# An attention and expert block on one core: the bound of the values made between input blocks 1 and 2, and maxima of two neighbouring banks taken by one operation

## The chip, the core and the metric

The kernel runs on one core of a Trainium2 chip. The metric is device time in microseconds (us), the median of several runs. In the profile PE is the matrix engine (TensorE), PEld its weight loads, DVE is VectorE, ACT is ScalarE, POOL is GpSimd and SP is the engine that issues the DMAs.

## What is computed

Everything is float32, for 2048 positions of width 128. One row of condition gives the shifts, scales and gates (`mod`). The first half is causal attention with 16 heads of width 64, the second a set of 8 gated experts.

```python
h = layernorm(x) * (1 + ca) + sa
q, k, v = split(h @ w_qkv + b_qkv)            # 16 heads, rope on q and k
scores = q @ k.T / sqrt(192) + alibi          # causal
x = x + ga * (softmax(scores) @ v @ w_out + b_out)
h = layernorm(x) * (1 + cb) + sb
x = x + gb * sum_e(gate_e(h) * (relu(h @ W1_e + b1_e) @ W2_e + b2_e))
```

## The kernel before

Each engine runs its own instruction list in order, and the lists wait for each other through counting semaphores. All placing is written out by hand.

**Setup.** The input comes in four blocks of 512 rows. For each block VectorE makes mean and deviation (L527, L534) and scales the rows (`first_scale`, L541 and L543); TensorE turns the block (four transposes, L1142), and ScalarE writes it out, modulated, as `hTh` and `qk` (L913, L915). `hTl` is what rounding left over: block 0 by VectorE (L708), blocks 1 to 3 by GpSimd (L1060). The weights of the values, `wv_f`, are split by ScalarE (L920) and GpSimd (L1053, `wv_lo`).

**The bound.** The values of all heads are kept as float16 pairs, scaled by a bound on their size. VectorE makes the bound of one row from the modulation (L565 to L570, `spread_row`) and the absolute weights `wv_abs` (L574, mark "bound"). TensorE multiplies the two (`bound_values`, L1279, two products of 512 columns, each seen as two records) into `psV`. VectorE takes the maximum of the 1024 columns (L710) and makes the scale from it (L711, L712, mark "scale"). Only then may TensorE start the 16 value steps (L1303 to L1305): its queue is 16 transposes, the bound, the projection of block 0 (`project`, L1150 to L1152), then the steps. In a value step ScalarE writes the high part (L933) and VectorE the low part (L724); rope (L583, L586) and, from step 7, the first head's maxima lie between.

**Slots.** Then follow 16 slots, one for each head h, each of 18 pair steps p. In a slot the scores of head h are exponentiated and weighed, the row maxima of head h+1 are taken, and head h+3 is projected. TensorE scores a bank for the maxima (`max_bank`, L1174, 512 columns, a mask L1179 on the diagonal), scores a pair for the exponentials (`score`, L1198 and L1201) and weighs (`weigh`, L1228 to L1232). ScalarE exponentiates (L874, L875). The low parts of the exponentials (L481) are mostly GpSimd's. VectorE has the maxima (L607), the low parts of q and k (L597), rope and the normalising (L627, L634).

**The ring of banks.** The maxima of a head are 34 entries m = 0 to 33, one bank each; 28 are a single 512-column product, the other six are two narrower ones. They use three PSUM banks in turn (`NR = 3`), so TensorE may score entry m+3 only when VectorE has reduced entry m; that wait (`ring_free`) stands at the weight load of the product. The entries per step are

```python
_new = [("max", m) for m in range(NM) if m * MAX_TO // NM == _p]   # p=8: 21 22 23, p=9: 24 25 26, p=10: 27 28, p=11: 29 30 31
```

The step p = 11 also projects a block of head h+3 in the same ring. In the setup, value steps 7 to 17 take the entries of the first head three at a time (the last step four).

## Time and profile before

| what | us |
|---|---|
| three runs | 1051.83, 1053.55, 1054.58 |
| median | 1053.55 |
| the profiled execution, its device time | 1052.14 |
| its span, first to last instruction | 1050.3 |
| setup up to the first value step | 28.5 |
| value steps and the first head's maxima | 28.5 to 92 |
| one slot | 45.6 |
| after the slots (projection, experts) | from about 810 |

Spans and stretches are of the profiled execution. "Idle before" in a row is what the engine stood still ahead of it, with the instruction that ended the wait. A row with a count covers several like instructions, from the start of the first to the end of the last.

### The profile page before, as it was taken

To read this page: it belongs to the slowest core of one execution; us is meant where nothing else is said; L and a number is where in the kernel's file an instruction comes from. 1 tells how busy PE (TensorE), PEld (TensorE's weight loads), DVE (VectorE), ACT (ScalarE), POOL (GpSimd) and SP (SyncE) were. 2 spreads that over 40 slices of the span, in tenths; PEclk is the share of its full clock that TensorE was granted. 3 is DMA by queue.
4 is the path that set the end of the run, shared out by engine and by line. 5 is a ranking of instruction groups with operands and counts; after the bars stand their busy time and mean duration, and the time that the engine had idled before them with its cause. 6 is when DMAs were issued, how large, how long until landed. Compare 5 with 4: busy or idle time off the path is not lost.

```text
span 1050.3 us, 26710 instructions
## 1 busy us (share of the span) xinstructions
PE 1001.6 (95%) x10372; PEld 788.4 (75%) x10372; DVE 911.0 (87%) x1544; ACT 790.9 (75%) x992; POOL 744.0 (71%) x623
## 2 busy tenths in 40 slices
PE   4798999999999999999999999999999989999997
PEld 2465787877778877787877778787887857878776
DVE  7795999999999999999999999997857668888887
ACT  4575777877777787877778777877788678878885
POOL 3686898989889898989989899898878680000000
PEclk9996999999999999999999999999999999999999
DMA  8498162634537153453715445272830533134100
GB/s 216 167 278 178 30 151 43 137 85 84 125 59 152 41 129 94 75 129 66 141 48 121 107 62 141 55 137 50 216 124 29 212 90 73 26 66 67 24 11 11
DMA packets 141072, 106.37 MB, mean 101 GB/s; under 512 B 112361, under 2 KB 116978, under 8 KB 140178
## 3 DMA queue, kind: packets, MB, share of 16 engines
q1 hardware_dynamic: 140946, 104.67, 42.8%
q8 instruction: 82, 1.34, 0.5%
q14 instruction: 44, 0.36, 0.1%
HBM read 36.28 MB, written 17.89 MB: 52 GB/s over the span
## 4 chain that ended last, share of the span: by engine, by line
PE 39%; POOL 31%; issue 19%; DVE 7%; ACT 3%; DMA 1%; POOLq 0%; SPq 0%; DVEq 0%; ACTq 0%
POOL prob_lo L481 26%; PE psB L1174 5%; PE psA L1198 4%; PE psA L1201 4%; POOL qk L1010 4%; PE psA L1410 3%; PE psB L1426 3%; PE psB L1428 3%; PE psA L1412 3%; PE psA L1411 3%; PE psB L1427 3%; PE psB L1228 2%; DVE mxp L607 2%; PE psB L1230 2%; PE psB L1232 2%
## 5 line engine op out<-in xcount | busy, mean ns | idle before, releaser
L481 POOL TENSOR_TENSOR prob_lo<-prob,prob_hi 128x512 f16<-128x512 f32 x468 | 551.7, 1202 | 63.7 <-ACT prob L875 59.5
L874 ACT ACTIVATE prob_hi<-psA 128x1024 f16<-128x1024 f32 (+1 forms) x288 | 281.7, 978 | 153.9 <-PE psA L1201 83.8
L607 DVE TENSOR_REDUCE mxp<-psB 128x1 f32<-128x512 f32 (+3 forms) x640 | 347.8, 600 | 23.2 <-PE psB L1179 11.3
L875 ACT ACTIVATE prob<-psA 128x1024 f32<-128x1024 f32 (+1 forms) x288 | 280.9, 975 | 0.0
L1198 PE MATMUL psA<-Qx,Kx 69*128 69x512 f32 (+3 forms) x640 | 240.8, 381 | 2.7 <-ACT prob L875 1.9
L1228 PEld LDWEIGHTS psB<-v,prob_hi 128*128 128x128 f16 x2176 | 200.2, 96 | 57.5 <-issue 27.7
L1228 PE MATMUL psB<-v,prob_hi 128*128 128x65 f16 x2176 | 234.2, 193 | 8.2 <-POOL prob_lo L481 6.5
L1230 PE MATMUL psB<-v,prob_hi 128*128 128x64 f16 x2176 | 233.1, 195 | 0.0
L1232 PE MATMUL psB<-v,prob_lo 128*128 128x65 f16 x2176 | 231.5, 191 | 0.0
L1201 PE MATMUL psA<-Ql,Kl 128*128 128x512 f32 (+3 forms) x640 | 230.0, 369 | 0.0
L1174 PE MATMUL psB<-Kx,Qx 68*128 68x512 f32 (+3 forms) x640 | 207.1, 413 | 2.1 <-DVE mxp L607 0.6
L1232 PEld LDWEIGHTS psB<-v,prob_lo 128*128 128x128 f16 x2176 | 203.0, 99 | 0.0
L1230 PEld LDWEIGHTS psB<-v,prob_hi 128*128 128x128 f16 x2176 | 202.3, 97 | 0.0
L1201 PEld LDWEIGHTS psA<-Ql,Kl 128*128 128x128 f32 x640 | 123.2, 193 | 18.3
L1198 PEld LDWEIGHTS psA<-Qx,Kx 69*128 69x128 f32 x640 | 122.5, 191 | 18.5 <-ACT prob L875 2.3
L1174 PEld LDWEIGHTS psB<-Kx,Qx 68*128 68x128 f32 x640 | 105.3, 193 | 29.0 <-DVE mxp L607 27.2
L481 DVE TENSOR_TENSOR prob_lo<-prob,prob_hi 128x512 f16<-128x512 f32 (+1 forms) x108 | 104.6, 982 | 20.2 <-ACT prob L875 17.8
L967 ACT ACTIVATE qk_parts<-psA,b_sb 128x512 fp32r<-128x512 f32 x128 | 87.9, 689 | 25.5 <-PE psB L1428 25.5
L1010 POOL TENSOR_TENSOR qk<-qk,rope_sin 128x512 f32<-128x512 f32 x56 | 90.7, 1620 | 23.1 <-DVE rope_sin L586 21.5
L794 DVE TENSOR_TENSOR qk_parts<-prob,qk_parts 128x512 fp32r<-128x512 f32 x128 | 86.0, 702 | 12.0 <-ACT qk_parts L967 10.9
L586 DVE SCALAR_TENSOR_TENSOR rope_sin<-psB,bqk_sb,cs 64x512 f32<-64x512 f32 x112 | 84.0, 750 | 3.6
L961 ACT ACTIVATE prob<-psA,b_sb 128x512 f32<-128x512 f32 x96 | 66.2, 689 | 5.4 <-PE psA L1412 5.4
(188 smaller groups left out, 1442.1 us busy)
## 6 DMA issues: line engine op xcount, KB each, us to landing
Kl<-qk_parts SPq DMA_DIRECT2D x128, 128.0 KB, 2.9
Ql<-qk_parts SPq DMA_DIRECT2D x64, 192.0 KB, 3.3
Kx<-qk_parts SPq DMA_DIRECT2D x64, 128.0 KB
v<-v_scratch SPq DMA_DIRECT2D x32, 256.0 KB, 5.7
att_scratch<-att SPq DMA_DIRECT2D x14, 512.0 KB, 4.2
Qx<-qk_parts SPq DMA_DIRECT2D x32, 192.0 KB
v_scratch<-prob_hi SPq DMA_DIRECT2D x16, 256.0 KB, 2.5
v_scratch<-prob_lo SPq DMA_DIRECT2D x16, 256.0 KB, 2.7
```

Of the source, the lines that this page charges most:

```text
L481: engine.tensor_tensor(strip(prob_lo, h, j), prob[:, j % (2 * NP), c0:c1], strip(prob_hi, h, j), ALU.subtract).then_inc(s_pl[low_by(h, j)], 1)
L607: red = dve.tensor_reduce(mxp[:, qt, k0 // TB:k0 // TB + 1], ring(k)[:, col:col + w], AX.X, ALU.max)
L874: act.activation(prob_hi[:, 2 * n:2 * n + 2, :].rearrange("p a b -> p (a b)")[:, c0:c1], scores, ACT.Exp)
L875: act.activation(prob[:, 2 * (p % NP):2 * (p % NP) + 2, :].rearrange("p a b -> p (a b)")[:, c0:c1], scores, ACT.Exp).then_inc(s_exp, 1)
L967: act.activation(hidden(qk_hi, q), unit_bank(q), ACT.Relu, bias=b1_sb[:, q % NQ:q % NQ + 1]).then_inc(s_hh, 1)
L1010: pool.tensor_tensor(qk[:, t], qk[:, t], rope_sin[:, b % 2, :], ALU.add).then_inc(s_qk, 1)
L1174: mm = pe.matmul(ring(k)[:, col:col + w], Qx[0:KA, g.par, qt * P:(qt + 1) * P], Kx[0:KA, g.par, k0:k0 + w], start=first, stop=True, skip_g ...
L1198: pe.matmul(o, Kx[0:KM, h.par, k], Qx[0:KM, h.par, q0:q0 + w], start=first, stop=False, skip_group_check=True)
L1201: mm = pe.matmul(o, Kl[:, h.par, k], Ql[:, h.par, q0:q0 + w], start=False, stop=True, skip_group_check=True)
L1228: pe.matmul(o, hi, v[:, 0:VW], start=(kt == 0 and t == 0), stop=False, skip_group_check=True)
L1230: pe.matmul(o[:, 0:DH], hi, v[:, VW:VW + DH], start=False, stop=False, skip_group_check=True)
L1232: mm = pe.matmul(o, lo, v[:, 0:VW], start=False, stop=(kt == TPB * b + min(t, 2)), skip_group_check=True)
```

## The change

The absolute weights are made by VectorE ahead of the scaling of blocks 2 and 3, and TensorE multiplies for the bound ahead of the transposes of block 2. The maxima: where two entries m and m+1 stand in one pair step, in neighbouring banks, are both single products of 512 columns, and write places of `mxp` that are one or four apart, one `tensor_reduce` over 2x512 columns takes both. It waits until both are scored and frees both banks at once. The pairs of a head are (3,4), (9,10), (16,17), (19,20), (21,22), (24,25), (27,28) and (30,31): 8 operations in place of 16.

```diff
--- before.py
+++ after.py
@@ -87,6 +87,24 @@
     RING_AT.append(list(range(len(RING), len(RING) + len(_new))))
     RING += _new
 assert len(RING) % NR == 0 and NPAIR % NP == 0
+
+
+
+
+def reductions():
+    m = 0
+    while m < NM:
+        n, step = 1, 0
+        if m + 1 < NM and (m + 1) % NR and any({m, m + 1} <= set(entries) for entries in RING_AT) and \
+                len(MAXES[m]) == len(MAXES[m + 1]) == 1:
+            (qt, k0, _, _, _), (next_qt, next_k0, _, _, _) = MAXES[m][0], MAXES[m + 1][0]
+            step = (next_qt - qt) * NB + (next_k0 - k0) // TB
+            n = 2 if step in (1, NB) else 1
+        yield m, n, step
+        m += n
+
+
+REDUCTIONS = list(reductions())
 
 
 def ring_before(k, projecting, projected):
@@ -568,10 +586,10 @@
             link(dve.tensor_tensor(ccol[:, 3:4], modc[:, 0:1], ccol[:, 3:4], ALU.max))
             link(dve.scalar_tensor_tensor(bound, bound, math.sqrt(D), ccol[:, 3:4], ALU.mult, ALU.add))
             link(dve.tensor_scalar(spread_row, ones[:], bound, None, ALU.mult))
+            dve.wait_ge(s_ld_wv, 16)
+            link(dve.scalar_tensor_tensor(wv_abs, wv_f, -1.0, wv_f, ALU.mult, ALU.max), "bound")
             first_scale(2)
             first_scale(3)
-            dve.wait_ge(s_ld_wv, 16)
-            link(dve.scalar_tensor_tensor(wv_abs, wv_f, -1.0, wv_f, ALU.mult, ALU.max), "bound")
 
             def rope(g, b, bank):
                 t = slice(b * TB, (b + 1) * TB)
@@ -597,15 +615,25 @@
                 dve.tensor_tensor(qk_parts[g.par][:, 1, t], qk[:, t], qk_parts[g.par][:, 0, t],
                                   ALU.subtract).then_inc(s_lo, 1)
 
-            def reduce_bank(g, k):
-                m = RING[k][1]
-                wait(dve, s_mm, g.count(NM, m + 1))
-                if m == 0:
-
-                    wait(dve, s_m, g.count(1, 0))
-                for qt, k0, w, col, _ in MAXES[m]:
-                    red = dve.tensor_reduce(mxp[:, qt, k0 // TB:k0 // TB + 1], ring(k)[:, col:col + w], AX.X, ALU.max)
-                red.then_inc(s_red, 1)
+            def reduce_banks(g, entries):
+
+                at = {RING[k][1]: k for k in entries if RING[k][0] == "max"}
+                for m, n, step in REDUCTIONS:
+                    if m not in at:
+                        continue
+                    bank = 1 + at[m] % NR
+                    wait(dve, s_mm, g.count(NM, m + n))
+                    if m == 0:
+                        wait(dve, s_m, g.count(1, 0))
+                    if n > 1:
+                        qt, k0, _, _, _ = MAXES[m][0]
+                        kb = k0 // TB
+                        to = mxp[:, qt:qt + n, kb] if step == NB else mxp[:, qt, kb:kb + n]
+                        red = dve.tensor_reduce(to, psB[:, bank:bank + n, :], AX.X, ALU.max)
+                    else:
+                        for qt, k0, w, col, _ in MAXES[m]:
+                            red = dve.tensor_reduce(mxp[:, qt, k0 // TB:k0 // TB + 1], psB[:, bank, col:col + w], AX.X, ALU.max)
+                    red.then_inc(s_red, n)
 
             def maxima(g):
                 wait(dve, s_red, g.count(NM, NM))
@@ -679,11 +707,11 @@
                         for b in range(NB - 1):
                             if BLOCK_END[b] // 2 + (not PARTED[BLOCK_END[b] // 2]) == p:
                                 normalise(h, b)
-                    for k in RING_AT[p] if index(h) or p >= AHEAD else ():
+                    if maximum and (index(h) or p >= AHEAD):
+                        reduce_banks(h.plus(1), RING_AT[p])
+                    for k in RING_AT[p]:
                         kind, n = RING[k]
-                        if kind == "max" and maximum:
-                            reduce_bank(h.plus(1), k)
-                        elif kind == "turn" and maximum:
+                        if kind == "turn" and maximum:
                             negate(h.plus(1), k)
                         elif kind == "proj" and projecting:
                             rope(h.plus(3), n, ring(k))
@@ -726,14 +754,12 @@
                                              ALU.subtract).then_inc(s_vcopy_v, 1)
                 for g, b in at_step(FIRST_ROPE_AT, step):
                     rope(first, b, psB[:, (b + 2) % NB, :])
-                for e in firsts(step):
-                    reduce_bank(first, e)
+                reduce_banks(first, firsts(step))
             maxima(first)
 
             negate(first, RING.index(("turn", 0)))
             for p in range(AHEAD):
-                for k in RING_AT[p]:
-                    reduce_bank(first.plus(1), k)
+                reduce_banks(first.plus(1), RING_AT[p])
             for j in (0, 1):
                 if low_by(first, j) == 0:
                     weights_low(dve, first, j)
@@ -1136,7 +1162,16 @@
             pe.matmul(psJ[:, 1, 0:D], spread_row, w_mod[:, 2 * D:3 * D],
                       start=True, stop=True).then_inc(s_p0, 1)
             pe.wait_ge(s_ld_masks, 32)
+            def bound_values():
+                pe.wait_ge(s_v0, mark["bound"])
+                for c in range(2):
+                    mm = pe.matmul(psV[:, c, :], spread_row, wv_abs[:, c * TB:(c + 1) * TB],
+                                   start=True, stop=True)
+                mm.then_inc(s_bd, 1)
+
             for b in range(NB):
+                if b == 2:
+                    bound_values()
                 pe.wait_ge(s_v0, mark["xn", b])
                 for t in range(TPB * b, TPB * (b + 1)):
                     mm = pe.transpose(psA[:, b, (t % TPB) * P:(t % TPB + 1) * P],
@@ -1273,15 +1308,7 @@
                         score(h.plus(1), p)
 
 
-            def bound_values():
-                pe.wait_ge(s_v0, mark["bound"])
-                for c in range(2):
-                    mm = pe.matmul(psV[:, c, :], spread_row, wv_abs[:, c * TB:(c + 1) * TB],
-                                   start=True, stop=True)
-                mm.then_inc(s_bd, 1)
-
             first = Head(0, 0)
-            bound_values()
             pe.wait_ge(s_v0, mark["hTl"])
             project(first, 0, psB[:, 2, :])
             pe.wait_ge(s_wvh, 1)
```

In VectorE's queue at the bound, before and then after (L574 and L590 are `wv_abs`, L541/L543 and L559/L561 the scaling of a block, L708 and L736 `hTl`):

```order
L570 TENSOR_SCALAR rope_sin<-ones,ccol 128x128
L541 RECIPROCAL rstd<-rstd 128x4
L543 TENSOR_SCALAR qk<-xt,mv,rstd 128x128 x4
L541 RECIPROCAL rstd<-rstd 128x4
L543 TENSOR_SCALAR qk<-xt,mv,rstd 128x128 x4
L574 SCALAR_TENSOR_TENSOR att<-att 128x1024
L708 TENSOR_TENSOR hTl<-qk,hTh 128x512
```

```order
L588 TENSOR_SCALAR rope_sin<-ones,ccol 128x128
L590 SCALAR_TENSOR_TENSOR att<-att 128x1024
L559 RECIPROCAL rstd<-rstd 128x4
L561 TENSOR_SCALAR qk<-xt,mv,rstd 128x128 x4
L559 RECIPROCAL rstd<-rstd 128x4
L561 TENSOR_SCALAR qk<-xt,mv,rstd 128x128 x4
L736 TENSOR_TENSOR hTl<-qk,hTh 128x512
```

The absolute weights moved ahead of two blocks' scaling.

In TensorE's queue at the same place, before and then after (L1142 and L1177 are transposes, L1279 and L1168 the bound, L1150 and L1185 the projection of block 0):

```order
L1136 MATMUL psB<-prob,rope_sin 128x128
L1142 MATMUL psA<-eye,qk 128x128 x16
L1279 MATMUL psB<-att,rope_sin 128x512 x2
L1150 MATMUL psB<-hTh,wh 128x512
L1151 MATMUL psB<-hTh,wl 128x512
L1152 MATMUL psB<-hTl,wh 128x512
```

```order
L1162 MATMUL psB<-prob,rope_sin 128x128
L1177 MATMUL psA<-eye,qk 128x128 x8
L1168 MATMUL psB<-att,rope_sin 128x512 x2
L1177 MATMUL psA<-eye,qk 128x128 x8
L1185 MATMUL psB<-hTh,wh 128x512
L1186 MATMUL psB<-hTh,wl 128x512
L1187 MATMUL psB<-hTl,wh 128x512
```

The bound's products stand between the second and third block's transposes, and no longer just ahead of the projection.

In VectorE's queue in a slot, pair steps 6 to 10, before and then after (L607 the maxima before, L632 a pair and L635 a single one after; L597 and L615 are `low_block`, L481 and L499 `weights_low`):

```order
L597 TENSOR_TENSOR qk_parts<-qk,qk_parts 128x512
L607 TENSOR_REDUCE mxp<-psB 128x1 x2
L481 TENSOR_TENSOR prob_lo<-prob,prob_hi 128x512
L607 TENSOR_REDUCE mxp<-psB 128x1 x3
L597 TENSOR_TENSOR qk_parts<-qk,qk_parts 128x512
L607 TENSOR_REDUCE mxp<-psB 128x1 x3
L627 RECIPROCAL rden<-psB 128x4
L634 TENSOR_TENSOR att<-psB,rden 128x4x64
L607 TENSOR_REDUCE mxp<-psB 128x1 x5
```

```order
L615 TENSOR_TENSOR qk_parts<-qk,qk_parts 128x512
L632 TENSOR_REDUCE mxp<-psB 128x2
L499 TENSOR_TENSOR prob_lo<-prob,prob_hi 128x512
L632 TENSOR_REDUCE mxp<-psB 128x2
L635 TENSOR_REDUCE mxp<-psB 128x1
L615 TENSOR_TENSOR qk_parts<-qk,qk_parts 128x512
L632 TENSOR_REDUCE mxp<-psB 128x2
L635 TENSOR_REDUCE mxp<-psB 128x1
L655 RECIPROCAL rden<-psB 128x4
L662 TENSOR_TENSOR att<-psB,rden 128x4x64
L632 TENSOR_REDUCE mxp<-psB 128x2
```

Everything but the reductions keeps its place; two reductions became one at four places here.

## Rows read from the trace of the kernel before

**Rows 1.** The page, busy time of each engine over the span
```profile
PE 1001.6 (95%) x10372; PEld 788.4 (75%) x10372; DVE 911.0 (87%) x1544; ACT 790.9 (75%) x992; POOL 744.0 (71%) x623
```

**Rows 2.** Windows: one head's 45.6 us in the slots; columns are window, length, busy per engine, clock, DMA share, GB/s
```profile
186.30:231.90 45.60, 45.16 (x577) 36.02 (x573) 42.98 (x74) 35.21 (x42) 41.67 (x36) 1.00 0.44 97
```

**Rows 3.** Waits of one head (418 to 463.6 us): total us, times, longest us
```profile
PEld psB L1174 <- DVE mxp L607: 1.3, 5, 0.4
...
PEld psB L1228 <- POOL prob_lo L481: 1.5, 4, 0.6
```

**Rows 4.** Timeline of the setup, VectorE: start us, us, engine, line, count, idle before
```profile
16.65 0.39 DVE L570 TENSOR_SCALAR rope_sin<-ones,ccol 128x128 f32<-128x128 f32 x1
...
17.29 3.14 DVE L543 TENSOR_SCALAR qk<-xt,mv,rstd 128x128 f32<-128x128 f32 x4
...
17.55 2.37 DVE L543 TENSOR_SCALAR qk<-xt,mv,rstd 128x128 f32<-128x128 f32 x1
...
21.58 1.22 DVE L574 SCALAR_TENSOR_TENSOR att<-att 128x1024 f32<-128x1024 f32 x1
...
26.66 1.22 DVE L710 TENSOR_REDUCE vscale<-psB 128x1 f32<-128x1024 f32 x1 [3.14 <-PE psB L1279]
```

**Rows 5.** The same stretch, TensorE and GpSimd
```profile
17.44 2.38 POOL L1053 TENSOR_TENSOR Kl<-att,Kl 128x1024 fp32r<-128x1024 f32 x1 [0.49 <-ACT Kl L920]
...
20.48 2.35 PE L1142 MATMUL psA<-eye,qk 128*128 128x128 f32 x8 [3.53 <-DVE qk L543]
...
22.86 3.70 PE L1279 MATMUL psB<-att,rope_sin 128*128 128x512 f32 x4
...
25.65 1.14 PE L1150 MATMUL psB<-hTh,wh 128*128 128x512 f32 x1
...
26.62 0.39 PE L1151 MATMUL psB<-hTh,wl 128*128 128x512 f32 x1
...
26.85 0.40 PE L1152 MATMUL psB<-hTl,wh 128*128 128x512 f32 x1
...
28.53 0.47 PE L1303 MATMUL psA<-Kl,hTh 128*128 128x512 f32 x1 [1.29 <-DVE vscale L712]
```

**Rows 6.** Timeline, end of the first head's maxima in the setup, VectorE
```profile
82.40 3.08 DVE L607 TENSOR_REDUCE mxp<-psB 128x1 f32<-128x512 f32 x5 [0.60 <-PE psB L1174]
```

**Rows 7.** Timeline of a later head, pair steps 9 to 11, VectorE
```profile
440.76 1.61 DVE L597 TENSOR_TENSOR qk_parts<-qk,qk_parts 128x512 fp32r<-128x512 f32 x1
...
442.29 1.87 DVE L607 TENSOR_REDUCE mxp<-psB 128x1 f32<-128x512 f32 x3
...
444.63 3.07 DVE L607 TENSOR_REDUCE mxp<-psB 128x1 f32<-128x512 f32 x5
```

**Rows 8.** The same stretch: GpSimd, TensorE's weight loads, TensorE, the exponentials
```profile
440.66 1.15 POOL L481 TENSOR_TENSOR prob_lo<-prob,prob_hi 128x512 f16<-128x512 f32 x1
...
443.62 0.19 PEld L1174 LDWEIGHTS psB<-Kx,Qx 68*128 68x128 f32 x1 [0.34 <-DVE mxp L607]
...
445.96 0.19 PEld L1174 LDWEIGHTS psB<-Kx,Qx 68*128 68x128 f32 x1 [0.41 <-DVE mxp L607]
...
443.12 1.00 PE L1174 MATMUL psB<-Kx,Qx 68*128 68x512 f32 x2
...
446.30 0.23 PE L1179 MATMUL psB<-maskq,eye 128*128 128x128 bf16 x1
...
445.08 1.02 ACT L874 ACTIVATE prob_hi<-psA 128x1024 f16<-128x1024 f32 x1 [0.76 <-PE psA L1201]
...
450.51 1.16 POOL L481 TENSOR_TENSOR prob_lo<-prob,prob_hi 128x512 f16<-128x512 f32 x1 [1.14 <-ACT prob L875]
```

**Rows 9.** Line view of L597: duration ns min/median/max, first and last start
```profile
L597 DVE TENSOR_TENSOR qk_parts<-qk,qk_parts x56: 679/1364/1610, 113.1 to 724.1; 128x512 fp32r<-128x512 f32 x56
```

**Rows 10.** Windows at TensorE's lower clock, columns as in rows 2
```profile
39.90:43.40 3.50, 2.86 (x6) 1.78 (x6) 3.40 (x4) 1.63 (x2) 2.46 (x3) 0.51 0.38 150
...
81.00:101.40 20.40, 17.07 (x54) 11.53 (x53) 10.43 (x21) 8.44 (x10) 11.44 (x10) 0.50 0.87 177
```

## Prediction

> **What bounds the kernel now.** I read the page first, then the windows of one head, the waits of that head, and then two places in the timeline row by row. The page has TensorE busy for 95% of the span and VectorE for 87% [rows 1]. In a slot it is closer: of 45.6 us TensorE has 45.16, VectorE 42.98 and GpSimd 41.67 [rows 2]. So a slot is bound by TensorE with two engines close behind, and what counts is where TensorE still waits. The waits of a head name two places worth more than a us at its loads: 1.5 us for the low parts of GpSimd, and 1.3 us (5 times) for a reduced bank of maxima [rows 3]. Most of these last hide under the products already running.
>
> Two facts about the slot matter for the pairs. First, TensorE is held by the ring only late in a head: the load for m=28 starts at 443.62 after 0.34 of idle, that for m=31 at 445.96 after 0.41 [rows 8]. Second, VectorE is itself held there. Its L597 starts at 440.76, 0.10 behind a GpSimd operation that runs from 440.66 to 441.81, and ends at 442.37, which is 0.56 behind that one's end [rows 7, 8]. Undisturbed it takes 0.68, in the median 1.36 [rows 9]. So it stands still until GpSimd is done, and what VectorE gains ahead of it is lost at it.
>
> The setup is a chain of its own. The first value step starts at 28.53, right behind VectorE's scale, which stands behind the maximum at 26.66, which waited 3.14 us for the bound's products from 22.86 to 26.56, which stand behind the transposes from 20.48 and `wv_abs` from 21.58 [rows 4, 5].
>
> **The bound, moved.** Nothing is added or removed. `spread_row` is ready at 17.04 and `wv_abs` takes 1.22 [rows 4]: it runs from 17.07 to 18.29. TensorE is idle from 16.95 to 20.48 (3.53 us [rows 5]), so the products run from 18.35 for 3.70 us, to 22.05. Behind `wv_abs` stand the blocks 2 and 3. Before, the four operations of block 2 took 3.14 us, one of them 2.37, beside GpSimd's L1053 from 17.44 to 19.82 [rows 4, 5]; the other three share the remaining 0.8, so four undisturbed take about 1.1. Now `wv_abs` comes first by 0.37 us. Either the two run side by side and block 2 ends at about 20.8, or GpSimd is put off to 18.3 and ends at 20.7 and block 2 at 21.6; I take the later. Block 3 then ends at about 22.9. TensorE, free at 22.05, turns block 2 until 23.2 and block 3 until 24.3 (2.35 us for both before). VectorE makes `hTl` (0.7) by 23.6, takes the maximum from then on, and as 1.9 us lie between the start of the maximum and the first value step (26.66 to 28.53), the scale would let that step start at 25.5. TensorE's projection from 24.3 lasts until 26.1 at the pace of the first of it (25.65 to 26.62, then two at 0.39 [rows 5]) and a little slower, so the first value step starts at 26.1, not at 28.53: **2.4 us gained**. The scale is then 0.6 us ahead of need; next late is TensorE's own queue. What stands behind passes it on: each value step needs the ones before it from ScalarE and VectorE, and both wait for TensorE at the first.
>
> The Trainium skill (SBUF — State Buffer, Who interferes with whom) says that a VectorE operation with two SBUF inputs excludes a GpSimd operation that reads SBUF, and the earlier one keeps the ports for its whole length. `wv_abs` is such an operation, which makes the later of my two cases the likely one; by the earlier the first value step would still start behind the projection, at 26.1. The trace agrees in the slots, where L597 ends 0.56 behind GpSimd's operation [rows 7, 8].
>
> **The pairs, what they save.** A reduction of 512 columns takes 0.68 and follows the last at 0.595: three take 1.87, five 3.07 [rows 7]. No pair is in the trace. Its nearest row is the maximum over 1024 columns, 1.22 [rows 4], so a pair takes 1.215 where two take 1.275: 0.06 us saved. The bounds are 0 (nothing but columns counts, each pair 1.275) and 0.12 (both fixed parts gone). 16 heads have 8 each, 128 pairs, 7.7 us of VectorE. But VectorE isn't the bound, and at L597 it waits for GpSimd.
>
> **What they cost.** The first bank of a pair comes free 0.54 us later, the second 0.06 earlier. At most pairs TensorE comes later than that. Not at (24,25) and (27,28). Before, VectorE reduces m=24 from 442.29 and m=25 until 443.56; TensorE starts m=27 at 443.12, not held, and m=28 waits until 443.62 [rows 7, 8]. A held load is followed by the next product 0.34 later (445.96 to 446.30 [rows 8]), others by 0.23 (26.62 to 26.85 [rows 5]). Before, the product behind m=28 starts at 443.62 + 0.34 = 443.96. After, the pair ends at 443.50; m=27 is held until 443.55, m=28 follows at 443.89, the next at 444.12: 0.16 later. The pair (27,28) starts 0.06 earlier than the 444.63 of before, at 444.57 (m=28 is scored by 444.4), and ends at 445.79 where m=28 ended at 445.91. Now m=30 is held, until 445.84, m=31 follows at 446.18, and the next at 446.41, where it was 446.30: **0.11 us a head**. The same sum with a pair of 1.275 gives 0.23, with one of 1.155 about 0. The ways on from there lead through TensorE: ScalarE's exponentials wait for its scores (0.76 at 445.08), GpSimd for them (1.14 at 450.51) [rows 8]. So I let 0.11 pass whole, for the 15 heads whose maxima are taken in slots: **1.65 us lost**.
>
> **The pairs in the setup.** From step 8 on the first head has the same pairs. Where VectorE sets the pace, five of them give 0.06 each back, and one that ends on the step's last bank costs 0.17 (0.34 - 0.23 + 0.12 less 0.06): **0.1 gained**. At the end, TensorE is at its lower clock, 0.50 of full and so 1.2 GHz [rows 10], and VectorE waits for it (0.60 idle at 82.40 [rows 6]). Pair (27,28) then starts 0.43 later, for m=28, and saves 0.06, and (30,31) releases m=33 later in turn: **0.5 lost**.
>
> **The sum.** -2.4 + 1.65 - 0.1 + 0.5 = -0.35. Against the profiled execution's own 1052.14 this is 1051.8. That one lies 1.4 below the median of the runs, 1053.55; on the median the sum gives **1053.2**.
>
> **The rivals.** *(A) The pairs cost nothing in the slots*, since a pair is shorter than 1.215 or GpSimd's 0.9 or so of slack per head takes the 0.11 in. For it: TensorE still waits 1.5 us a head for GpSimd [rows 3]. Against it: GpSimd there waits for ScalarE and that for TensorE [rows 8]. Time: 1053.2 - 1.65 - 1.2 (0.08 a head more off) = 1050.3. Chance 0.15.
>
> *(B) L597 gets ahead of GpSimd.* It comes 0.10 behind; pair (21,22) brings it 0.06 nearer. From 0.10 saved on, VectorE would go first, would end L597 at 441.4, and have (24,25) done 1 us earlier. No load would be held: 0.3 at m=28 (443.96 against 443.12 + 0.34 + 0.23) and, by the same sum, 0.25 at m=31 come back, against the 0.11 lost. 14 heads have this L597: 14 x 0.65 = 9.1, and the time is 1044. For it: the order of the two hangs on 0.04 us. Against it: the 1.22 of the long maximum. Chance 0.08. This is how the page cited above would have it come out once VectorE is first: GpSimd would then wait, for 0.6.
>
> *(C) Slower.* The banks held longer cost their whole stall: 0.43 at m=27 and 0.29 at m=30 (445.55 to 445.84), 0.72 in all, if VectorE has no backlog there that the old order paid for anyway. That decides as soon as the next waits aren't VectorE's own. 15 x 0.72 = 10.8 in place of 1.65: 1062.4. With half of it 1057. For it: TensorE has 0.4 us idle per slot. Against it: before, m=28 and m=31 were held as well. Chance 0.12, most of it for the half.
>
> *(D) The moved bound gives nothing*: blocks 2 and 3 come 1.6 later through TensorE, and the first value step waits for ScalarE's modulated blocks or GpSimd's split of the weights. Both are ready by 26.1 and 20.7 by the sum above. Or a later stretch takes it back. Time: 1055.6. Chance 0.1.
>
> The forecast has 0.55. Beside all of these TensorE's clock moves the setup. It was at half from 39.9 to 43.4 and from 81.0 to 101.4 [rows 10], each behind a stretch with idle times of 1 to 2 us on TensorE. The first costs about 1.2 us (2.9 us for six products where 5 x 0.23 and 0.4 would do); the second is six times as long, and part of it is VectorE's time in any case. The three runs lie 2.75 us apart. A shift of 2.4 us can move either, both ways.
>
> **Range and chances.** The forecast alone is good for 1051 to 1055.5. With A, D and the half of C it is **1048.5 to 1057**, which leaves out B and the whole of C. A measurement of this kernel tells about 0.3%, 3.2 us, from no change. Faster by more: B, most of A, a little of the forecast: 0.24. Slower by more: C and a piece of D: 0.14. Within: 0.62.
>
> **What would show it.** The setup: `wv_abs` at 17.1, the bound's products from 18.4, first value step near 26.1. If it starts at 28, D holds. The pairs: their duration against 1.215. The ring: loads for m=27 and m=30 held for 0.4 and 0.3, and the distance of two heads 45.7 us, not 45.6. L597: if its median falls from 1.36 towards 0.68, B holds. The forecast is wrong if the order of GpSimd and VectorE turns anywhere in a head, for that is paid 14 times; or if the clock's low stretches come or go.

## The result, and the profile after

| | median of 15 runs, us | lowest to highest |
|---|---|---|
| before, beside the changed kernel | 1054.81 | 1051.50 to 1056.57 |
| changed | 1056.98 | 1054.97 to 1061.38 |

The ratio is 1.0031, with a 95% interval of 1.0018 to 1.0044: the change makes the kernel 0.3% slower, where 1053.2 us, a little faster or the same, had been predicted. The profiled execution took 1056.74 us (span 1055.0), 4.6 more than the one of before. That one lay 2.7 us below the median of its 15 runs, this one 0.2 below, so the two traces differ by 2.4 us more than the medians.

The page, and the window of one head (columns as in [rows 2]):

```profile
PE 999.1 (95%) x10372; PEld 790.1 (75%) x10372; DVE 918.8 (87%) x1416; ACT 790.9 (75%) x992; POOL 740.0 (70%) x623
```

```profile
186.52:232.46 45.94, 45.16 (x577) 36.24 (x573) 43.76 (x66) 35.28 (x42) 41.30 (x36) 1.00 0.45 97
```

Against [rows 1, 2] TensorE's busy time in a head is the same to the hundredth, 45.16, and the head is 0.34 longer. VectorE has 128 instructions less and is busy 7.8 us longer, though its reductions became shorter: its other operations take longer. Most of that turns out not to matter, as the experiments show.

The setup after, VectorE, then GpSimd and TensorE (L590 is `wv_abs`, L738 to L740 the maximum and the scale, L1168 the bound's products, L1330 the first value step), which answer to [rows 4, 5]:

```profile
17.07 1.23 DVE L590 SCALAR_TENSOR_TENSOR att<-att 128x1024 f32<-128x1024 f32 x1
...
23.23 1.22 DVE L738 TENSOR_REDUCE vscale<-psB 128x1 f32<-128x1024 f32 x1
...
24.68 0.16 DVE L740 RECIPROCAL vscale<-vscale 128x1 f32<-128x1 f32 x1
```

```profile
17.45 3.06 POOL L1079 TENSOR_TENSOR Kl<-att,Kl 128x1024 fp32r<-128x1024 f32 x1 [0.49 <-ACT Kl L946]
...
18.36 3.78 PE L1168 MATMUL psB<-att,rope_sin 128*128 128x512 f32 x4 [1.40 <-DVE att L590]
21.93 1.51 PE L1177 MATMUL psA<-eye,qk 128*128 128x128 f32 x8
23.25 0.49 PE L1185 MATMUL psB<-hTh,wh 128*128 128x512 f32 x1
...
25.10 0.47 PE L1330 MATMUL psA<-Kl,hTh 128*128 128x512 f32 x1 [0.89 <-DVE vscale L740]
```

The first value step starts 3.43 us earlier (28.53 before). The slots are where the time goes. VectorE, pair steps 9 to 12 of one head (L632 is a pair, L635 a single reduction, L640 the maxima over all blocks, L615 `low_block`), and TensorE's weight loads and GpSimd in the same stretch, which answer to [rows 7, 8]:

```profile
442.52 1.67 DVE L615 TENSOR_TENSOR qk_parts<-qk,qk_parts 128x512 fp32r<-128x512 f32 x1
444.11 1.21 DVE L632 TENSOR_REDUCE mxp<-psB 128x2 f32<-128x1024 f32 x1
...
446.39 1.22 DVE L632 TENSOR_REDUCE mxp<-psB 128x2 f32<-128x1024 f32 x1
447.79 0.69 DVE L635 TENSOR_REDUCE mxp<-psB 128x1 f32<-128x512 f32 x1 [0.18 <-PE psB L1209]
448.56 1.22 DVE L632 TENSOR_REDUCE mxp<-psB 128x2 f32<-128x1024 f32 x1
449.71 0.74 DVE L601 SCALAR_TENSOR_TENSOR qk<-psB,bqk_sb,cs 128x512 f32<-128x512 f32 x1
...
453.49 0.22 DVE L640 TENSOR_REDUCE mx<-mxp 128x16 f32<-128x64 f32 x1
453.63 1.80 DVE L615 TENSOR_TENSOR qk_parts<-qk,qk_parts 128x512 fp32r<-128x512 f32 x1
```

```profile
445.38 0.30 PEld L1209 LDWEIGHTS psB<-Kx,Qx 68*128 68x128 f32 x2 [0.35 <-DVE mxp L632]
...
447.65 0.30 PEld L1209 LDWEIGHTS psB<-Kx,Qx 68*128 68x128 f32 x2 [0.22 <-DVE mxp L632]
...
453.60 1.28 POOL L1036 TENSOR_TENSOR qk<-qk,rope_sin 128x512 f32<-128x512 f32 x1
```

The loads for m=27 (445.38) and m=30 (447.65) are held, as predicted. New is what VectorE does: before, m=27 to m=31 were one row of 3.07 from 444.63 [rows 7]; from its start to the start of rope (447.62) were 2.99 us. Now it is 3.32 us from 446.39 to 449.71: VectorE waits for m=29, and (30,31) starts 0.77 after m=29, where single ones follow at 0.595. Then it runs into L640 with nothing but the 0.03 us between some of its operations, as before, so all 0.33 arrive there. And the `low_block` (L615) behind L640 now starts 0.03 us behind GpSimd's L1036 and takes 1.80, where before it came first and took 0.68. This is called the turned order below.

Below, a kernel's head distance is measured from the maxima (L612 before, L640 after) of the third head to those of the fourteenth, over 11; before it is 45.63, after 45.96 (two rows each):

```profile
177.59 0.22 DVE L612 TENSOR_REDUCE mx<-mxp 128x16 f32<-128x64 f32 x1
...
679.53 0.22 DVE L612 TENSOR_REDUCE mx<-mxp 128x16 f32<-128x64 f32 x1
```

```profile
177.81 0.22 DVE L640 TENSOR_REDUCE mx<-mxp 128x16 f32<-128x64 f32 x1
...
683.33 0.22 DVE L640 TENSOR_REDUCE mx<-mxp 128x16 f32<-128x64 f32 x1
```

### The profile page after: what moved, and what is told of

Read it like the earlier page. It is cut to its first block, busy times and chain, and to the rows that moved or that the text cites. A ratio compares the mean times of both kernels' runs of the same rounds, so it can differ in the third digit from the quotient of the medians.

```text
span 1055.0 us, 26710 instructions
## 1 busy us (share of the span) xinstructions
PE 999.1 (95%) x10372; PEld 790.1 (75%) x10372; DVE 918.8 (87%) x1416; ACT 790.9 (75%) x992; POOL 740.0 (70%) x623
## 4 chain that ended last, share of the span: by engine, by line
PE 43%; POOL 27%; issue 18%; DVE 5%; ACT 3%; DMA 2%; SPq 1%; POOLq 0%; DVEq 0%; ACTq 0%
POOL prob_lo L499 22%; PE psB L1209 7%; PE psA L1233 5%; PE psA L1236 5%; POOL qk L1036 3%; PE psA L1437 3%; PE psB L1453 3%; PE psB L1263 3%; PE psA L1438 3%; PE psB L1455 2%; PE psA L1439 2%; PE psB L1454 2%; PE psB L1265 2%; PE psB L1267 2%; DVE mxp L632 1%
## 5 line engine op out<-in xcount | busy, mean ns | idle before, releaser
L499 POOL TENSOR_TENSOR prob_lo<-prob,prob_hi 128x512 f16<-128x512 f32 x468 | 552.7, 1205 | 72.3 <-ACT prob L901 68.8
L635 DVE TENSOR_REDUCE mxp<-psB 128x1 f32<-128x512 f32 (+3 forms) x384 | 193.5, 548 | 25.7 <-PE psB L1209 12.3
L1209 PE MATMUL psB<-Kx,Qx 68*128 68x512 f32 (+3 forms) x640 | 202.5, 411 | 7.8 <-DVE mxp L632 7.0
L632 DVE TENSOR_REDUCE mxp<-psB 128x2 f32<-128x1024 f32 x128 | 155.6, 1215 | 6.7 <-PE psB L1209 3.4
L499 DVE TENSOR_TENSOR prob_lo<-prob,prob_hi 128x512 f16<-128x512 f32 (+1 forms) x108 | 103.5, 971 | 19.8 <-ACT prob L901 17.4
L993 ACT ACTIVATE qk_parts<-psA,b_sb 128x512 fp32r<-128x512 f32 x128 | 87.9, 689 | 25.5 <-PE psB L1455 25.5
L1036 POOL TENSOR_TENSOR qk<-qk,rope_sin 128x512 f32<-128x512 f32 x56 | 85.2, 1521 | 23.1 <-DVE rope_sin L604 23.0
```

The source lines that it names most:

```text
L499: engine.tensor_tensor(strip(prob_lo, h, j), prob[:, j % (2 * NP), c0:c1], strip(prob_hi, h, j), ALU.subtract).then_inc(s_pl[low_by(h, j)], 1)
L632: red = dve.tensor_reduce(to, psB[:, bank:bank + n, :], AX.X, ALU.max)
L635: red = dve.tensor_reduce(mxp[:, qt, k0 // TB:k0 // TB + 1], psB[:, bank, col:col + w], AX.X, ALU.max)
L1036: pool.tensor_tensor(qk[:, t], qk[:, t], rope_sin[:, b % 2, :], ALU.add).then_inc(s_qk, 1)
L1209: mm = pe.matmul(ring(k)[:, col:col + w], Qx[0:KA, g.par, qt * P:(qt + 1) * P], Kx[0:KA, g.par, k0:k0 + w], start=first, stop=True, skip_g ...
```

## The experiments

Theory 1, formed on these traces, made the turned order of L615 and L1036 the main loss. It fell in the first four runs. Theory 2 took its place: a pair costs by waiting for its second bank and by freeing its first one late, and VectorE's end of the maxima sets the head. The table has all times, each beside its own runs of before, with the ratio's 95% interval and the head distance:

| kernel | median, before, us | ratio (95%) | head, us |
|---|---|---|---|
| changed | 1056.98, 1054.81 | 1.0031 (1.0018 to 1.0044) | 45.96 |
| bound alone | 1052.86, 1054.02 | 0.9988 (0.9971 to 1.0005) | 45.62 |
| the same again | 1051.60, 1054.05 | 0.9973 (0.9960 to 0.9986) | 45.64 |
| pairs alone | 1059.76, 1054.02 | 1.0059 (1.0038 to 1.0080) | 45.93 |
| changed, slots without (30,31) | 1056.60, 1054.02 | 1.0027 (1.0013 to 1.0041) | 45.78 |
| before, slots with (30,31) alone | 1056.54, 1054.02 | 1.0021 (1.0006 to 1.0035) | 45.82 |
| bound, pairs in slots only | 1056.78, 1054.65 | 1.0024 (1.0011 to 1.0038) | 45.97 |
| bound, pairs in setup only | 1054.47, 1054.05 | 1.0000 (0.9984 to 1.0015) | 45.64 |
| bound, slots without (24,25), (27,28), (30,31) | 1053.17, 1054.65 | 0.9985 (0.9971 to 0.9999) | 45.64 |
| bound, slots with (24,25) alone | 1055.01, 1053.69 | 1.0015 (1.0001 to 1.0029) | 45.77 |
| bound, slots with (27,28) alone | 1052.12, 1053.69 | 0.9990 (0.9974 to 1.0006) | 45.65 |
| bound, single, wait as pairs | 1054.88, 1054.65 | 1.0005 (0.9994 to 1.0017) | 45.82 |
| bound, single, freed as pairs | 1055.53, 1054.65 | 1.0015 (1.0002 to 1.0028) | 45.92 |
| bound, single, both | 1058.07, 1054.05 | 1.0041 (1.0024 to 1.0057) | 46.13 |
| bound, third low_block earlier | 1062.00, 1054.05 | 1.0071 (1.0052 to 1.0089) | 46.33 |

The traces show where a head is lost. Each head is laid against the maxima of the head before it (medians of the eleven heads of each trace). VectorE starts m=27 38.8 to 38.9 us behind them in every kernel of the table but the last, and rope to the next maxima takes 3.79 in all. What differs is the time from m=27 to rope:

| kernel | m=27 to rope, us |
|---|---|
| before; bound alone; pairs in setup only; slots without the three late pairs | 2.99 |
| with (27,28) alone | 3.01 |
| with (30,31) alone; single, wait as pairs | 3.15 |
| with (24,25) alone; without (30,31); single, freed as pairs | 3.20 |
| changed; pairs alone; pairs in slots only | 3.32 |
| single, both | 3.38 |
| third low_block earlier (m=27 at 39.1) | 3.42 |

**The bound alone.** The edit is the part of the diff on `wv_abs` and `bound_values`.

> The kernel before with the bound moved and no pair. Theory 1 (the bound's move gains in the setup and keeps it; all of the loss is the pairs'): first value step 3.4 us earlier, the first head's maxima 3 us earlier up to the last of them, heads 45.6 us apart as before, and the whole 2.5 to 3.5 us faster than before. Rival (the gain of the setup is taken back later in any case, by TensorE's clock or by waits of the first heads): head 2 starts no earlier than before, and the time is within 1 us of before.

Its first head's maxima are at 84.54 (87.58 before), the second's at 129.90 (131.97): 3.0 and 2.1 us earlier. The time is 1.2 us less, below the 2.5 expected, and can't be told from no change: the interval holds 1.

> The kernel with the bound alone once more, to see what of its trace is the kernel's and what the execution's. If the stretch of low clock at 728 to 732 us belongs to the execution: it is not there, or another one is, and the head distances are 45.62 again. If it belongs to the kernel: it is there again at 728 to 732 and costs 1.5 us.

Again the maxima are 2.9 and 1.8 us earlier at the first two heads; now the time is 2.45 us less, and the interval is clear of one. The stretch of low clock at 728 to 732 was there again, which by the expectation speaks for the kernel. Two traces don't show it, though: this one has the same idle times of TensorE ahead of the stretch as the trace of before, which has no fall there. What decides stays open (see "The clock").

**The pairs alone.** `wv_abs` goes back behind the scaling of blocks 2 and 3, and the products to their old place:

```diff
-                if b == 2:
-                    bound_values()
...
             first = Head(0, 0)
+            bound_values()
```

> The changed kernel with the bound at its old place. Theory 1: 0.31 us more for each of the 14 to 15 heads whose maxima are taken in slots, and 0.5 to 2 us more at the end of the first head's maxima: 5 to 6.5 us slower than before. Rival (the loss of the changed kernel comes from the moved bound, say by the stretches of TensorE's low clock that it shifts): within 2 us of before.

5.7 us slower, as Theory 1 had it: the loss is the pairs'. But the same trace is what felled its mechanism. Four heads in a row, VectorE (here too L640 is the maxima and L615 the fourth `low_block`):

```profile
271.25 0.22 DVE L640 TENSOR_REDUCE mx<-mxp 128x16 f32<-128x64 f32 x1
271.39 0.68 DVE L615 TENSOR_TENSOR qk_parts<-qk,qk_parts 128x512 fp32r<-128x512 f32 x1
...
317.15 0.22 DVE L640 TENSOR_REDUCE mx<-mxp 128x16 f32<-128x64 f32 x1
317.29 1.79 DVE L615 TENSOR_TENSOR qk_parts<-qk,qk_parts 128x512 fp32r<-128x512 f32 x1
...
363.09 0.22 DVE L640 TENSOR_REDUCE mx<-mxp 128x16 f32<-128x64 f32 x1
363.23 0.68 DVE L615 TENSOR_TENSOR qk_parts<-qk,qk_parts 128x512 fp32r<-128x512 f32 x1
...
409.01 0.22 DVE L640 TENSOR_REDUCE mx<-mxp 128x16 f32<-128x64 f32 x1
```

L615 takes 0.68 and 1.79 in turn, and the heads are 45.90, 45.94 and 45.92 apart. Of the 1.1 us that the turned order costs VectorE, 0.02 to 0.04 reach the next maxima.

**Choosing the pairs.** For this and the next runs `reduce_banks` takes some pairs apart, by a set of first entries for the first head's maxima and one for those in slots. The first such run has this edit:

```diff
+SETUP_APART, SLOT_APART = (), (30,)
...
-                for m, n, step in REDUCTIONS:
+                single = SLOT_APART if index(g) else SETUP_APART
+                for m, n, step in [r for m, n, step in REDUCTIONS
+                                   for r in ([(m, 1, 0), (m + 1, 1, 0)] if n > 1 and m in single else [(m, n, step)])]:
```

> The changed kernel, with m=30 and m=31 taken one by one in the slots; all other pairs, and all of the setup, stay. Theory 1 (the pair (30,31) waits for the later bank, makes VectorE 0.3 us late, and so turns the order of the fourth L615 of a head and GpSimd's L1036): L615 starts ahead of GpSimd again and takes 0.68 us in place of 1.79; heads 45.75 us apart, where the changed kernel has 45.94 and the one before 45.63; 2.5 to 3 us faster than the changed kernel. Rival (held banks alone, the order doesn't matter): L615 0.68 us too, but heads no less than 45.9 apart, since (24,25) and (27,28) hold TensorE as before.

L615 takes 0.68 again and the heads are 45.78 apart, as expected. The time fell by less than its interval (ratio 1.0027 against 1.0031), where 2.5 us had been expected; its 12 runs have a mean granted clock of 0.984, those of the changed kernel 0.986. In the profiled one TensorE's clock was at the lower level at 38 to 45, at 735 to 738 and at 851 to 854, none of which the trace of the changed kernel has.

The next takes before, and in its slots that one pair:

```diff
+SETUP_APART, SLOT_APART = (3, 9, 16, 19, 21, 24, 27, 30), (3, 9, 16, 19, 21, 24, 27)
```

> The kernel before with nothing changed but the pair (30,31) in the slots: no other pair, the bound at its old place. Theory 1: if this pair alone makes VectorE 0.1 us late or more (its fourth low_block stood 0.08 us ahead of GpSimd), the order turns and each head takes about 0.2 us more: 2.5 to 3.5 us slower than before. If it makes VectorE late by less than 0.08 us, the order stays and the time is that of before within 0.5 us. Rival (every pair costs a like share of the 0.31 us): 0.04 us a head, 0.6 us.

2.5 us slower, heads 0.19 longer, the order turned: the numbers of Theory 1, but not its cause, as the rows show. VectorE (L638 single, L635 the pair, L602 rope, L643 the maxima, L616 `low_block`):

```profile
446.95 1.88 DVE L638 TENSOR_REDUCE mxp<-psB 128x1 f32<-128x512 f32 x3
448.96 1.22 DVE L635 TENSOR_REDUCE mxp<-psB 128x2 f32<-128x1024 f32 x1
450.10 0.74 DVE L602 SCALAR_TENSOR_TENSOR qk<-psB,bqk_sb,cs 128x512 f32<-128x512 f32 x1
...
453.89 0.22 DVE L643 TENSOR_REDUCE mx<-mxp 128x16 f32<-128x64 f32 x1
454.02 1.75 DVE L616 TENSOR_TENSOR qk_parts<-qk,qk_parts 128x512 fp32r<-128x512 f32 x1
```

From 446.95 to rope are 3.15 us, where before it was 2.99 [rows 7]. The pair starts 2.01 after m=27; m=30 alone would have at 3 x 0.595 = 1.79. These 0.22 of waiting for m=31, less the 0.06 that a pair saves, are the 0.16 that rope is late. The head is 0.19 longer, so nearly all of its loss was there before L616 took its extra 1.07; the other 0.03 is about what the turned order gave above.

**Wait or release?** Both with single reductions throughout, so no operation is shorter. The first has only the pair's wait, at all eight pairs of a head in the slots (`LATER` are their first entries):

```diff
-                    wait(dve, s_mm, g.count(NM, m + n))
+                    both = index(g) > 0 and m in LATER
+                    wait(dve, s_mm, g.count(NM, m + n + both))
```

> The bound moved, all reductions one by one, but in the slots the first of each two of the eight pairs starts only when both banks are scored. It frees its bank as early as a single one does. This has the pair's wait and nothing of its late release. Theory 2: m=30 starts late for m=31, VectorE ends the head's maxima about 0.17 to 0.25 us later, heads 45.8 to 45.9 apart; the other waits cost nothing. Rival (the late release is what costs): heads 45.62 apart.

The second has only the late release:

```diff
-                    red.then_inc(s_red, n)
+                    if index(g) == 0 or m not in LATER:
+                        red.then_inc(s_red, n + (index(g) > 0 and m - 1 in LATER))
```

> The bound moved, all reductions one by one and each waiting for its own bank, but in the slots both banks of each of the eight pairs are freed at the end of the second. This has the pair's late release and nothing of its wait. Theory 2: (24,25) and (27,28) make TensorE late for m=27 and m=30, m=29 and m=31 come later to VectorE, heads 45.7 to 45.8 apart. Rival (the wait is all): heads 45.62 apart.

VectorE at m=27 to m=31 and at the fourth `low_block` (L617), in the first:

```profile
443.83 3.23 DVE L640 TENSOR_REDUCE mxp<-psB 128x1 f32<-128x512 f32 x5
...
450.90 1.76 DVE L617 TENSOR_TENSOR qk_parts<-qk,qk_parts 128x512 fp32r<-128x512 f32 x1
```

and in the second:

```profile
443.82 3.29 DVE L639 TENSOR_REDUCE mxp<-psB 128x1 f32<-128x512 f32 x5
...
450.96 0.68 DVE L617 TENSOR_TENSOR qk_parts<-qk,qk_parts 128x512 fp32r<-128x512 f32 x1
```

The wait costs 0.20 a head and turns the order; the release costs 0.29 (45.915 against 45.624), above the 0.08 to 0.18 expected, and does not turn it. Together they make 0.49, and the run with both, which comes next, 0.50. The five reductions last 0.16 and 0.22 longer than the 3.07 of [rows 7]. In the second m=27 itself starts 0.07 later than with the bound alone, behind banks freed late, which with 0.22 makes the 0.29. So both traits cost, and the turned order comes with the smaller of the two losses and not with the larger.

The third has both edits:

> The bound moved, all reductions one by one, but in the slots with both traits of a pair at each of the eight: the first waits until both banks are scored, and both are freed at the end of the second. Two single operations take 0.06 us more than a pair. Theory 2: heads 45.95 to 46.1 apart, at least as far as with pairs (45.94), the share above that being what the shorter operation saves. Rival (the 1024-column operation itself has a cost that single ones haven't): heads below 45.9 apart, nearer than with pairs.

The heads are 46.13 apart, 0.50 more than with the bound alone, and 0.17 more than with true pairs. That 0.17 is what the shorter operations give back: 8 x 0.06 = 0.48 are saved on VectorE, and a third of it reaches the head. The rival, a price of the long operation itself, fell.

**Which pairs?** With the bound moved, and the setup's maxima single:

```diff
+SETUP_APART, SLOT_APART = (3, 9, 16, 19, 21, 24, 27, 30), (24, 27, 30)
```

> The bound moved; the setup's maxima one by one; in the slots the pairs (3,4), (9,10), (16,17), (19,20) and (21,22) only. Theory 2: these five hold nothing that is waited for, so heads 45.60 to 45.65 us apart as with the bound alone, and the time is that of the bound alone within 0.5 us. Rival (every pair costs a like share, 0.04 us): heads 45.8 apart, 3 us slower than the bound alone. A gain over the bound alone is expected by neither, since L615 is held by GpSimd at the same moment.

The heads are 45.64 apart, and the ratio, 0.9985, lies between the two of the bound alone: five pairs in a slot neither cost nor give. Then (24,25) and (27,28), each alone:

> The bound moved and, in the slots, the pair (24,25) alone; all else one by one. The sum of the prediction: TensorE 0.16 us late behind m=28, so heads 45.7 to 45.78 apart. Theory 2: m=27 is held and comes late, but VectorE still has m=26, a reciprocal and a multiplication ahead of it, so it is not late and the heads are 45.62 to 45.66 apart; the 0.15 of the three pairs without (30,31) is then that of (27,28).

> The bound moved and, in the slots, the pair (27,28) alone; all else one by one. The sum of the prediction held this pair to cost nothing beyond what the one before it had cost, since m=31 is held in any case. Theory 2: m=30 is held for the pair's end and reaches VectorE late, so heads 45.65 to 45.75 apart. Rival (it alone is free): 45.62.

The loads held by the pair (24,25) and by the pair (27,28), in the first and in the second of these kernels, and VectorE's reductions behind:

```profile
441.47 0.30 PEld L1212 LDWEIGHTS psB<-Kx,Qx 68*128 68x128 f32 x2 [0.40 <-DVE mxp L635]
...
442.47 3.28 DVE L638 TENSOR_REDUCE mxp<-psB 128x1 f32<-128x512 f32 x5
```

```profile
443.32 0.30 PEld L1212 LDWEIGHTS psB<-Kx,Qx 68*128 68x128 f32 x2 [0.44 <-DVE mxp L635]
...
443.24 1.92 DVE L638 TENSOR_REDUCE mxp<-psB 128x1 f32<-128x512 f32 x3
```

(24,25) costs 0.15 a head: m=27 to m=31 take 3.28 instead of 3.07, since TensorE is late for m=29, and 0.06 of it the pair had saved before. (27,28) costs 0.03 or nothing, though its load is held as long (0.44 against 0.40). Theory 2 had it the other way round here. The prediction's sum had these two about right, 0.11 for both. With the 0.19 of (30,31) the three come to 0.37, and together they cost 0.33.

**The setup.** Pairs there only, then in the slots only; the first head's maxima are at 87.15 and 84.36, with the bound alone at 84.54, in the changed kernel at 86.94.

```diff
+SETUP_APART, SLOT_APART = (), (3, 9, 16, 19, 21, 24, 27, 30)
```

> The bound moved, pairs in the setup only (the first head's maxima); in the slots all reductions one by one. Theory 2 (wait and late release of a pair cost what they cost; in the setup's tail about 2.5 us of the first head's maxima, of which a us is caught up in the first slot): heads 45.62 apart, the first head's maxima done 2 to 2.6 us later than with the bound alone, and the whole 1 to 2 us slower than the bound alone. Rival (the pairs in the setup cost nothing in the end, since the first slot catches it up): the time of the bound alone within 0.3 us at the same mean clock.

```diff
+SETUP_APART, SLOT_APART = (3, 9, 16, 19, 21, 24, 27, 30), ()
```

> The changed kernel, with the first head's maxima in the setup taken one by one. Theory 2 (the pairs cost by what they make VectorE wait for and by what they free late, in the setup's tail as in the slots; the order of L615 and GpSimd is only a sign of it): the first head's last maximum starts 2 us earlier than in the changed kernel, heads stay 45.94 us apart, and the whole is 1.5 to 2 us faster than the changed kernel at the same mean clock. Rival (TensorE, at its low clock there, sets the tail whatever the pairs): less than 0.5 us.

VectorE at the end of the first head's maxima, in the changed kernel and with the bound alone (L607 single, L612 the maxima):

```profile
80.29 1.23 DVE L632 TENSOR_REDUCE mxp<-psB 128x2 f32<-128x1024 f32 x1 [1.54 <-PE psB L1209]
...
83.03 1.22 DVE L632 TENSOR_REDUCE mxp<-psB 128x2 f32<-128x1024 f32 x1 [0.92 <-PE psB L1214]
85.38 1.53 DVE L635 TENSOR_REDUCE mxp<-psB 128x1 f32<-128x384 f32 x4 [1.13 <-PE psB L1214]
86.94 0.22 DVE L640 TENSOR_REDUCE mx<-mxp 128x16 f32<-128x64 f32 x1
```

```profile
77.46 4.99 DVE L607 TENSOR_REDUCE mxp<-psB 128x1 f32<-128x512 f32 x8
82.98 1.53 DVE L607 TENSOR_REDUCE mxp<-psB 128x1 f32<-128x384 f32 x4 [0.53 <-PE psB L1188]
84.54 0.22 DVE L612 TENSOR_REDUCE mx<-mxp 128x16 f32<-128x64 f32 x1
```

With pairs VectorE and TensorE, at 1.2 GHz there, wait for each other by turns: 1.54, 0.92 and 1.13 us idle where single ones had 0.53. The first head's maxima come 2.6 us later in both comparisons, the second's 1.2 to 1.6. Not all of the 2.6 is the pairs'. In the changed kernel the clock fell at 77.5, with pairs in the slots only at 80.5. And in the trace with pairs in the setup only there was a low stretch at 42.7 to 46.2, which the bound alone hadn't, and its first reduction was 0.8 us late already. From the first reduction to the maxima single ones took 33.0 to 33.1 us where the clock fell at 80 to 81, and pairs 34.9 where it fell at 80.3: about 1.8 us are the pairs'. The wait of 1.54 is then a shorter one:

```profile
80.50 1.23 DVE L635 TENSOR_REDUCE mxp<-psB 128x2 f32<-128x1024 f32 x1 [0.44 <-PE psB L1212]
```

In the changed kernel the same stretch took 36.0; the 1.1 above 34.9 go with the earlier fall. In the medians pairs in the setup alone came out 2.9 us above the bound alone beside it, more than the 1 to 2 expected; how much of that is the clock's can't be told from these runs. The run with pairs in slots only was expected 1.5 to 2 us below the changed kernel and is 0.0007 below in ratio, less than the intervals: inconclusive in its time, though its trace has the gain, 1.6 us, up to the third head.

**Rival B, tried in part.** On the bound alone, the third `low_block` goes ahead of the reduction of m=23, and so ahead of the GpSimd operation that it stood 0.10 behind; at its old place it is left out:

```diff
+                        if kind == "max" and n == EARLY_LOW:
+                            for g, b in blocks_at(LOW_AT, p, h, projecting, attend and placing):
+                                low_block(g, b)
```

> The bound alone, and the third low_block of a head taken by VectorE ahead of the reduction of m=23 in place of behind it, which puts it ahead of GpSimd's operation instead of 0.1 us behind it. The prediction's rival B: it takes 0.68 us in place of 1.6, VectorE is 0.9 us earlier for m=24 to m=28, no load is held, and each head takes up to 0.65 us less: 9 us faster. Theory 2 (who is late at the end of the maxima sets the head): VectorE is earlier for m=24, but TensorE scores no faster, so less than 0.3 us a head, and GpSimd, put off by 0.6, may take that back: between 4 us faster and 2 us slower than the bound alone.

Outside both expectations: 10.4 us slower than the bound alone beside it, with heads 0.7 longer. VectorE's `low_block` (L598), and TensorE's load behind it:

```profile
445.37 1.08 DVE L598 TENSOR_TENSOR qk_parts<-qk,qk_parts 128x512 fp32r<-128x512 f32 x1
...
447.10 0.19 PEld L1187 LDWEIGHTS psB<-Kx,Qx 68*128 68x128 f32 x1 [1.27 <-DVE mxp L608]
```

It did get ahead, by 0.49 us, and that GpSimd operation takes 1.60 now, where it took 1.15. But it stands 0.14 behind the GpSimd operation before that one, of 256 columns, and so takes 1.08 (1.60 before), not the 0.68 of the rival. And m=23 comes free a us later, so TensorE's load is held for 1.27. An order that spares VectorE half a us and delays a bank by one loses 0.7 a head. B's own order, with m=23 reduced first and nothing of GpSimd in the way, was not run.

**The clock.** In the trace of before and in that without the three late pairs, TensorE has the same two idle times near 730 us, here the rows and the windows behind them, before first:

```profile
729.08 0.20 PE L1228 MATMUL psB<-v,prob_hi 128*128 128x65 f16 x1 [1.18 <-DVE prob_lo L481]
...
730.00:735.00 5.00, 4.68 (x69) 4.00 (x70) 1.11 (x2) 3.92 (x6) 3.25 (x3) 1.00 0.49 115
```

```profile
729.63 0.20 PE L1266 MATMUL psB<-v,prob_hi 128*128 128x65 f16 x1 [1.18 <-DVE prob_lo L500]
...
730.00:735.00 5.00, 4.30 (x43) 3.90 (x39) 0.85 (x3) 3.19 (x4) 2.80 (x3) 0.66 0.55 126
```

Behind the same 1.18 us the granted clock stays at 2.4 GHz in one and falls to 1.2 for a part of the window in the other. Such a fall costs 1.5 us: the last two heads' maxima are 44.7 us apart with it and 43.2 without. The runs spread with the mean granted clock: of the 29 runs of before beside the first four experiments, the seven with 0.987 took 1053.0 to 1054.0 us, the nine with 0.984 took 1056.0 to 1056.9. Nine of the sixteen traces have a fall at this place, and all have idle time ahead of it (1.17 to 1.21 us in fifteen, one row of 2.02 in the last). Whether a kernel can choose its side was not settled; with the bound alone both traces had the fall. Head distances, measured ahead of that place, don't depend on it.

## Why the prediction was wrong

**Setup, the bound.** `wv_abs` at 17.07, the products at 18.36: as predicted. GpSimd's L1079 took 3.06 instead of 2.38, the second of the two cases weighed. The first value step came 3.43 earlier, not 2.4: the eight transposes took 1.51 instead of the 2.35 that was carried over, and the projection's first product 0.49 instead of 1.14, so TensorE was done at 24.21, not at 26.1, and the scale was last again, 0.4 ahead of the 25.5 it was given. Then a part was lost again at once: with the bound alone TensorE is idle for 0.47 at 27.19 for GpSimd's `hTl`, ahead of the projection of block 1, and for 1.77 at 34.02 for VectorE's low part of the values. The value step that started there started at 36.46 before, which leaves 2.44 (2.96 in the changed kernel, which has its own start at 33.50). So "what stands behind passes it on" was wrong by 1.0, and the first value step by as much the other way; that 2.4 were left is luck. In the medians the bound alone gave 1.2 and 2.45 us. The size of this term held, its working did not.

**Slots, the failed step.** "What they cost" priced only banks that come free late. For (24,25) and (27,28) that gave 0.11 a head, and with all pairs but (30,31) it measured 0.15. The pair (30,31) stood in the sum of the slots at nothing. Its price, 0.19, is the wait for its second bank: m=31 is ready 0.22 us after VectorE is free for m=30. With the wait alone, and no late release, the price was 0.20; that run had the wait at all eight pairs, and one with this pair's wait by itself was not made. The prediction did price such a wait, 0.43, for the setup, and didn't ask for it in the slots, where [rows 8] already had m=31's load held at 445.96. With it went the sentence that "the ways on from there lead through TensorE". They lead through VectorE: from rope to the maxima VectorE took 3.79 in every kernel, and what it is late at rope, the head is late. The term was 1.65, and measured 0.33 x 13 = 4.3 us.

**Setup, the pairs.** The sum had 0.5 lost and 0.1 gained. The first head's maxima come 2.6 us later, of which about 1.8 are the pairs', and the second's 1.2 to 1.6. Counted was the wait for m=28 and the late release of m=33; the rows have three waits, as each pair hands its delay to the other engine and gets it back at the next. The prediction also read 1.2 us of cost into the low stretch at 39.9 to 43.4. It cost nothing there: the value steps at 36.46, 39.96 and 43.49 are as far apart as those at 34.02, 37.51 and 41.05 with the bound alone, which had no such stretch.

**The sum.** -2.1 (the bound, at the second head) + 1.4 (pairs in the setup) + 4.3 = +3.6. Up to the fourteenth head's maxima the two traces differ by 3.8 (683.33 against 679.53), and in the whole by 4.6. The medians have +2.2; why less than the traces was not found.

**The test that the prediction named.** It called itself wrong if the order of GpSimd and VectorE turned anywhere. It turned, 12 times of 13, and that was a bystander: with the late release alone it doesn't turn and the head is 0.29 longer; with pairs alone it turns, for most of the run, at every other head, and the heads are alike to 0.03. The Trainium skill (SBUF — State Buffer, Who interferes with whom) states that issue order decides which of the two engines blocks. The traces agree, 0.68 when VectorE is 0.08 ahead and 1.80 when it is 0.03 behind. What such a block costs the kernel is another question, and here, at the fourth `low_block`, the answer is 0.02 to 0.04 us a head.

**The rivals.** A fell: pairs are not free. B didn't come: the pair (21,22) brought the third L615 0.06 nearer to GpSimd, as reckoned, but it still starts 0.04 behind and takes 1.67. Where it was put ahead the kernel lost, but with m=23 put off as well, so what B would give stays untested. C, half a held stall at 0.36 a head, has the size (1057) and one half of the mechanism. D fell, though a wait of its kind, for GpSimd's `hTl`, took a part of the gain.

**What beats both kernels.** The bound moved and nothing else: 0.9988 of before, which can't be told from 1, and 0.9973, which can. Five pairs per slot beside it change nothing.

## What to carry to other kernels

Joining two operations that each wait for their own input adds two waits: for the later input, and for the earlier output's release. Price both at every place, on the engine that runs the joined operation as well as on the one that feeds it, by the distance in the trace between "engine free" and "second input ready". Where that distance is larger than what the joined operation saves, and the engine has no idle time up to what the next stage waits for, joining loses, as at (30,31) (0.22 against 0.06); where nothing behind waits, as at the first five pairs of a slot, it neither costs nor gives. And an engine that the whole reports as second busiest can still be the one through which the chain goes.

## What the runs showed of the hardware

A reduction over two neighbouring PSUM banks (2x512 columns) took 1.215 us in the mean of 128, two single ones 1.275: the fixed part saved is 0.06 us, as estimated from the 1024-column maximum. In the setup TensorE's products run slowly at first: the bound's four records took 3.70 us before and 3.78 after. The first product of the projection behind them still took 1.14 before, at 25.65, and 0.49 after, at 23.25, with TensorE at work from 20.48 and from 18.36; later ones take 0.39. The column of the granted clock reads 1.00 in either stretch, so it doesn't show this. A VectorE `low_block` 0.04 to 0.14 us behind a GpSimd operation ended 0.55 us behind that one's end. The clock's fall near 730 us comes behind the same idle time in some executions and not in others.
